# Last norm's gamma, beta and rotation combined into tables inside the run loop, with the small per-token spreads moved ahead of it

## The chip, the cores and the metric

The kernel runs on 1 core of one Trainium2 chip. The metric is device time in microseconds, median of the runs. A "run" in the text below is also the kernel's own word for a window of four batch rows that share an expert; to keep the two apart it is called a **window** here. Engines are named as in the profile: PE (TensorE), DVE (VectorE), ACT (ScalarE), POOL (GpSimd), SP (SyncE, which issues DMAs).

## The reference, cut to what matters

Input x is 32 x 32 x 128 (batch, sequence, features). Four layers follow each other:

```
x = L0(x, domain)      # adapter 128 -> 32 -> 128, expert per batch row, residual, layer norm
x = L1(x, expert)      # 128 -> 512 -> 128 with one of 8 experts per batch row, residual, layer norm
x = L2(x, condition)   # one of three MLPs per batch row, residual, layer norm * gamma + beta
x = L3(x, theta, phi)  # rotation of feature pairs, angles per batch row
# L2's end and L3, per token, v = x + out:
mu, var = mean(v), var(v)
z = (v - mu) * rsqrt(var + 1e-5) * gamma + beta
x0, x1, x2, x3 = z.reshape(.., 32, 4)
out = [x0*ct + x1*st, -x0*st + x1*ct, x2*cp + x3*sp, -x2*sp + x3*cp]
```

ct, st, cp, sp are the cosines and sines of theta and phi of that batch row.

## The kernel before, in words

The 1024 tokens are 8 tiles of 128 rows (t = 0 to 7, four batch rows each). **L0** works on all tiles at once and ends in x1T, features on partitions. Batch rows are then sorted by expert, and **L1** is a loop over NW = 14 windows. For window w PE does `up(w)` (8 passes of 128x128), `down(w-1)` (a transpose of xrT, then 8 passes) and `backT(w-3)`. DVE does in its iteration w: `norm_stats(w-1)` (st, mv), `scatter(w-3)` (x2T), in odd w a load of two window records into registers, `residual(w+1)` (xrT), `normalize(w-1)` (z). POOL turns mv into rstd between mv and z and then gathers the columns of window w+4 (xs). ACT does the gelu of `up`. `down(w+1)` and `backT(w-1)` wait for z of window w-1, as its bank of PSUM is used again.

**L2** works on two halves of 4 tiles, the second in two quarters. `last_layer(g)` leaves the centred sums of a group of tiles in PSUM. Then, per group: ACT squares and sums them (`l2_squares`), POOL raises to the power -0.5 (`rstd_of`), DVE multiplies by gamma (u), multiplies by rstd and adds beta (z), DVE multiplies two strided halves by sines (y_b), ACT two by cosines (y_a), and DVE adds (y); tile 0's sines and group 2's sums are POOL's. Finished tiles are stored as rows of 32 tokens by DMAs that SP or ACT issue, or by one indirect DMA of POOL (tiles 1, 5, 6).

Per-token values (three masks `holds`, eight angle columns `trig`, and the row number of each token) are spread from 32 batch rows to 128 partitions by three small PE products in window 1, between `up(1)` and `down(0)`. ACT copies two of them out of PSUM.

The order of work is written out by hand: each engine has its own block, and semaphores join them.

Of the kernel before, what the change touches and what calls it, by code (L numbers as in the profile page):

```python
# [33 lines left out]
P = 128  # L34
# [18 lines left out]
L0_WAITS = (1, 0, 5)  # L53
# [17 lines left out]
GROUPS_2 = ((0, 1), (2, 3), (4, 5), (6,), (7,))  # L71
LAST_BANK = (7, 0, 6, 2, 3)
POOL_SINES = 0
POOL_SUM = 2
# [7 lines left out]
QUARTER_OF = (0, 0, 1, 2, 2)  # L82
SP_ROWS = {0: range(BT), 2: range(BT), 3: range(BT), 7: range(BT - 1)}
ACT_ROWS = {4: range(BT), 7: range(BT - 1, BT)}
Y_COUNT = {0: 1, 1: 2, 2: 3, 3: 4, 6: 5, 7: 6}


def conditional_layers(nc, x, idx_domain, idx_expert, idx_cond, theta, phi,
# [5 lines left out]
    with ctx:  # L94
# [3 lines left out]
        def sem(name):  # L98
# [87 lines left out]
        trig = sb("trig", [P, 8, NT])  # L186
        holds = sb("holds", [P, 3, B])
# [31 lines left out]
        u2 = sb("u2", [P, NT, D])  # L219
        z2 = sb("z2", [P, NT, D])  # L220
        y_a = sb("y_a", [P, NT, D])
        y_b = sb("y_b", [P, NT, D])
# [20 lines left out]
        hold_r_ready, rank_order_psum, holds_ready, sines_r_ready = (  # L243
            sem("hold_r_ready"), sem("rank_order_psum"), sem("holds_ready"), sem("sines_r_ready"))
# [17 lines left out]
        z0T_psum, x1_ready = sem("z0T_psum"), sem("x1_ready")  # L262
# [13 lines left out]
        z2_ready, yb_ready, yb_dve_ready, y_ready, y_pool_ready = (  # L276
            sem("z2_ready"), sem("yb_ready"), sem("yb_dve_ready"), sem("y_ready"), sem("y_pool_ready"))
        ya_ready = sem("ya_ready")
# [4 lines left out]
        block = ctx.enter_context(nc.Block())  # L283

# [74 lines left out]
        def fours(v, t):  # L359

            return v.rearrange("p t (q f) -> p t q f", f=4)[:, t, :, :]

        def trig4(k, t):

            return trig[:, None, k:k + 4, t].to_broadcast([P, D // 4, 4])

        def pairs(v, t):

            return v.rearrange("p t (q a f) -> p t q a f", a=2, f=2)[:, t, :, :, :]

# [9 lines left out]
        def _(sp):  # L380
# [64 lines left out]
        def _(pe):  # L445
# [99 lines left out]
            for g, group in enumerate(GROUPS_0):  # L545
                pe.wait_ge(z0_ready[g], 1)
                for t in group:
                    last = T.transpose(z0T(t), z0[:, t, :], ident[:, :])
                last.then_inc(z0T_psum, 1)
                keep_warm(L0_WAITS[g], 2)  # L550

# [14 lines left out]
            def down(w, e):  # L566
                pe.wait_ge(xr_ready, w + 1)
                if w >= 2:
                    pe.wait_ge(z1_ready, w - 1)
# [15 lines left out]
            for w in range(NW):  # L585
                e_next = window_expert(ENG.PE, w)
                up(w)
                if w == 1:
                    pe.wait_ge(ld_vec2, 16 * 7)
                    T.transpose(bank[1][:, 0:NR - R_NR], vec_rows2[:, :], ident[0:NR - R_NR, 0:NR - R_NR])  # L590
                    pe.wait_ge(hold_r_ready, 1)
                    T.matmul(bank[1][:, P:P + 3 * B], ones[:, :], hold_r.rearrange("b c r -> b (c r)"),
                             start=True, stop=True)
                    pe.wait_ge(spread_ready, 1)
                    T.matmul(bank[1][:, 2 * P:2 * P + 8 * NT], to_rows.rearrange("b r s -> b (r s)"),
                             spread.rearrange("b k t -> b (k t)"), start=True, stop=True)
                    pe.wait_ge(spread_o_ready, 1)
                    T.matmul(bank[1][:, 3 * P:3 * P + NT], to_rows.rearrange("b r s -> b (r s)"),
                             spread_o[:, :], start=True, stop=True).then_inc(rank_order_psum, 1)
# [19 lines left out]
            def last_layer(g):  # L619
# [3 lines left out]
                pe.wait_ge(w_last_ready, 1)  # L623
                for t in GROUPS_2[g]:
# [39 lines left out]
        def _(act):  # L664
# [35 lines left out]
            V.activation(sines[:, 4:8:2], ang[:, 2:4], ACT.Sin)  # L700
            V.activation(sines[:, 5:8:2], ang[:, 2:4], ACT.Sin, scale=-1.0).then_inc(sines_ready, 1)
# [28 lines left out]
            for w in range(NW):  # L730
# [3 lines left out]
                for c in range(NC1):  # L734
# [3 lines left out]
                    if c % 2:  # L738
                        last.then_inc(gelu_done, 1)
                if w == 1:  # L740
                    act.wait_ge(rank_order_psum, 1)
                    V.copy(vecT[:, R_NR:], bank[1][:, 0:NR - R_NR]).then_inc(small_ready, 1)
                    V.copy(holds.rearrange("p c r -> p (c r)"), bank[1][:, P:P + 3 * B]).then_inc(holds_ready, 1)
                    V.copy(trig.rearrange("p k t -> p (k t)"), bank[1][:, 2 * P:2 * P + 8 * NT]).then_inc(trig_ready, 1)
# [33 lines left out]
            def l2_cosines(g):  # L778

                for t in GROUPS_2[g]:  # L780
                    act.wait_ge(z2_ready, t + 1)
                    for a in range(2):
                        last = V.activation(pairs(y_a, t)[:, :, a, :], pairs(z2, t)[:, :, a, :], ACT.Copy,  # L783
                                            scale=trig[:, 2 * a, t:t + 1])
                    last.then_inc(ya_ready, 1)

# [5 lines left out]
            l2_cosines(0)  # L792
# [3 lines left out]
            l2_cosines(1)  # L796
            for g in (2, 3, 4):
                l2_squares(g)
            l2_cosines(2)
            l2_cosines(3)  # L800
            order = {t: tile_rows(ENG.Activation, t, rows) for t, rows in ACT_ROWS.items()}
            act.wait_ge(y_pool_ready, 1)
            store_tile(act, 4, ACT_ROWS[4], order[4])
            act.wait_ge(y_ready, Y_COUNT[7])
            store_tile(act, 7, ACT_ROWS[7], order[7])


        @block.vector
        def _(dve):
# [124 lines left out]
            blocks = window_blocks(ENG.DVE, 0)  # L934
            dve.wait_ge(rstd_ready, 2)
# [50 lines left out]

            dve.wait_ge(x1_ready, 2)
            for j, c in zip(rest, cols):
# [3 lines left out]
            dve.wait_ge(tile_consts, 1)  # L992
            dve.wait_ge(order_c_ready, 1)
            V.scalar_tensor_tensor(spread_o[:, :], tile_less_rank[:, :], order_c[:, 0:1], of_tile[:, :], ALU.add, ALU.mult
                                   ).then_inc(spread_o_ready, 1)

            for w in range(NW):
# [6 lines left out]
                if w == 2:  # L1004
                    dve.wait_ge(trig_ready, 1)
                    V.tensor_scalar(token_i[:, :], bank[1][:, 3 * P:3 * P + NT], lane[:, 0:1], None, ALU.add
                                    ).then_inc(token_ready, 1)
# [21 lines left out]
            def l2_gamma(g):  # L1029
                dve.wait_ge(last_psum, g + 1)  # L1030
                dve.wait_ge(sumsq_ready, L0_SUMS + g + 1)
                dve.wait_ge(ld_rows, 32)
                for t in GROUPS_2[g]:
                    last = V.tensor_tensor(u2[:, t, :], tile2(t), g2r[:, :], ALU.mult)  # L1034
                return step(last)

            def l2_beta(g, gamma):
                dve.wait_ge(rstd_ready, L0_SUMS + g + 1)
                after(gamma)
                for t in GROUPS_2[g]:  # L1040
                    V.scalar_tensor_tensor(z2[:, t, :], u2[:, t, :], rstd[:, t:t + 1], be2r[:, :],  # L1041
# [247 lines left out]
```

## Time and profile before

| | us |
|---|---|
| median of 3 runs | 76.4 (76.25 to 77.38) |
| the profiled execution | 76.25 |
| its span on the core | 74.5 |
| PE busy | 66.0 (89%) |
| DVE busy | 48.8 (66%) |
| ACT busy | 46.3 (62%) |
| POOL busy | 45.3 (61%) |
| mean granted TensorE clock | 0.968 of full |

The span is the time from the first to the last instruction; the execution's time is 1.75 us longer. Busy shares are means over stages with different limits: L0 until about 20.7 us, the window loop until about 50, L2's products until 67.5, and then the last norm, the rotation and the stores until 74.5. To cost a change one has to read the stage in which it lies, and there what ended each wait.

### The profile page before, as it was taken

The numbers are of one execution on the slowest core, as the hardware profiler recorded it, in microseconds if no ns is written. First come the engines' busy times: TensorE is split into PE (matmuls) and PEld (weight loads), VectorE is DVE, ScalarE is ACT, GpSimd is POOL, SyncE is SP. The second block draws the span as 40 slices with busy tenths as digits, with TensorE's granted clock in tenths as the row PEclk, the third lists the DMA queues.
The fourth block names the chain that finished last, engine by engine and source line by source line (L and its number), as shares of the span: only waits on it lengthen the run. The fifth ranks groups of instructions, "written<-read, shape, count | busy, mean of one in ns | idle before, by whom it ended". The sixth has DMA issues, their size and how long they took to land.

```text
span 74.5 us, 2092 instructions
## 1 busy us (share of the span) xinstructions
PE 66.0 (89%) x482; PEld 57.6 (77%) x482; DVE 48.8 (66%) x177; ACT 46.3 (62%) x154; POOL 45.3 (61%) x146
## 2 busy tenths in 40 slices
PE   4999999999999999999999999999999999992000
PEld 4976596978889999999999999975447999991000
DVE  4998978572740456777777777766753096988920
ACT  0253699848799455666677766633737498697400
POOL 5994677165175277678888694442490085778870
PEclk9999999999999999999999999999999999999755
DMA  0690399997864366173435440000000000011132
GB/s 1 155 213 16 106 304 294 286 257 176 267 193 136 83 232 176 40 200 109 124 120 153 128 154 9 0 0 0 0 0 0 9 0 0 9 49 40 35 79 71
DMA packets 7924, 7.86 MB, mean 106 GB/s; under 512 B 1991, under 2 KB 5033, under 8 KB 7913
## 3 DMA queue, kind: packets, MB, share of 16 engines
q1 hardware_dynamic: 7156, 7.38, 35.2%
q10 hardware_dynamic: 660, 0.16, 1.3%
q0 software_dynamic: 96, 0.20, 0.9%
q8 instruction: 4, 0.07, 0.4%
q14 instruction: 8, 0.06, 0.3%
HBM read 7.21 MB, written 0.52 MB: 104 GB/s over the span
## 4 chain that ended last, share of the span: by engine, by line
PE 75%; DVE 8%; ACT 5%; issue 3%; POOL 3%; DVEq 2%; POOLq 0%
PE bank L561 17%; PE bank L574 17%; PE bank L611 8%; PE bank L453 5%; PE bank L497 3%; PE bank L502 2%; PE bank L466 2%; PE bank L571 2%; PE bank L582 2%; DVE y_b L1052 2%; DVE z L1041 2%; PE bank L616 2%; PE bank L617 2%; ACT y_a L783 1%; PE bank L534 1%
## 5 line engine op out<-in xcount | busy, mean ns | idle before, releaser
L736 ACT ACTIVATE hT<-bank,vecT 128x128 f32<-128x128 f32 x56 | 16.2, 368 | 8.5 <-PE bank L561 8.4
L561 PE MATMUL bank<-xs,wi_st 128*128 128x128 f32 x112 | 14.7, 276 | 0.2 <-POOL xs L1192 0.2
L574 PE MATMUL bank<-wo,hT 128*128 x112 | 14.8, 275 | 0.0
L561 PEld LDWEIGHTS bank<-xs,wi_st 128*128 128x128 f32 x112 | 13.5, 192 | 0.3 <-issue 0.3
L574 PEld LDWEIGHTS bank<-wo,hT 128*128 128x128 f32 x112 | 13.7, 192 | 0.0
L1192 POOL COPY xs<-x1T 128x32 f32 x54 | 8.9, 209 | 3.4 <-ACT x1T L726 2.4
L769 ACT ACTIVATE h<-bank,vecT 128x512 f32<-128x512 f32 (+1 forms) x13 | 7.5, 589 | 4.5 <-PE bank L611 3.2
L1207 POOL TENSOR_TENSOR rstd<-vpe,mhalf 128x1 f32<-128x1 f32 x14 | 8.1, 575 | 1.2
L453 PE MATMUL bank<-busy 128*128 128x128 f32 x44 | 7.7, 334 | 1.1 <-DVE busy L828 1.1
L1206 POOL TENSOR_SCALAR vpe<-mv 128x1 f32<-128x1 f32 x14 | 3.2, 226 | 8.9 <-DVE mv L961 8.9
L968 DVE TENSOR_SCALAR z<-bank,mv,rstd 128x128 f32<-128x128 f32 x14 | 5.7, 410 | 4.1 <-POOL rstd L1207 1.9
L453 PEld LDWEIGHTS bank<-busy 128*128 128x128 f32 x44 | 7.0, 243 | 1.2 <-DVE busy L828 1.1
L611 PE MATMUL bank<-x2T,w 128*128 128x512 f32 (+1 forms) x20 | 7.8, 507 | 0.0
L975 DVE TENSOR_SCALAR x2T<-bank,vecT 128x128 f32 x14 | 5.7, 410 | 2.4 <-PE bank L582 0.8
L1170 POOL TENSOR_TENSOR rstd<-sumsq,mhalf 128x2 f32<-128x2 f32 (+1 forms) x5 | 3.2, 644 | 5.2 <-ACT squares L774 5.2
L960 DVE BATCH_NORM_STATS2 st<-bank 128x6 f32<-128x128 f32 x14 | 4.1, 296 | 2.9 <-PE bank L574 2.8
L955 DVE TENSOR_SCALAR xrT<-xs,vecT 128x128 f32<-128x128 f32 x14 | 4.0, 287 | 1.9 <-issue 1.3
L611 PEld LDWEIGHTS bank<-x2T,w 128*128 128x128 f32 x20 | 3.6, 190 | 1.9 <-issue 1.7
L1226 POOL TENSOR_TENSOR h<-h,holds 128x512 f32<-128x512 f32 (+1 forms) x4 | 3.9, 995 | 1.5 <-ACT h L769 1.2
L783 ACT ACTIVATE y_a<-z,trig 128x64 f32<-128x64 f32 x14 | 3.9, 344 | 1.0 <-DVE z L1041 1.0
L1034 DVE TENSOR_TENSOR u<-bank,g2r 128x128 f32<-128x128 f32 x8 | 2.0, 286 | 3.8 <-ACT squares L774 3.0
L774 ACT ACTIVATE squares<-bank,root_eps 128x128 f32<-128x128 f32 x8 | 2.8, 357 | 1.7 <-PE bank L632 1.7
(192 smaller groups left out, 138.4 us busy)
## 6 DMA issues: line engine op xcount, KB each, us to landing
wi_st<-in_L_cond_Wi SPq DMA_DIRECT2D x14, 256.0 KB, 2.9
x_tok<-in_x SPq DMA_DIRECT2D x2, 256.0 KB, 3.9
out_x<-y SPq DMA_DIRECT2D x15, 16.0 KB, 1.4
w<-in_L_cond_w_sr SPq DMA_DIRECT2D x1, 128.0 KB, 3.6
w2s<-in_L_cond_w_sr SPq DMA_DIRECT2D x1, 128.0 KB, 3.0
out_x<-y ACTq DMA_DIRECT2D x5, 16.0 KB, 1.7
ew<-in_L_cond_expert_W ACTq DMA_DIRECT2D x1, 64.0 KB, 3.1
up_rows<-in_L_cond_up_W SPq DMA_DIRECT2D x1, 64.0 KB, 3.9
```

The costliest lines, as they stand in the source:

```text
L453: T.matmul(bank[b][:, 0:P], busy[:, :], busy[:, :], start=True, stop=True)
L561: last = T.matmul(up_chunk(w, c), wi_st[:, w % 3, c * P:(c + 1) * P], xs[:, w % NXS, :], start=True, stop=True)
L574: last = T.matmul(o, hT[:, w % 2, c * P:(c + 1) * P], wo[:, bass.ds(e, 1), c, :], start=False, stop=(c == NC1 - 1))
L611: T.matmul(bank[L2_BANK[h, k]][:, cols[0]:cols[1]], w1[:, k, :], x2T[:, h * HC + cols[0]:h * HC + cols[1]], start=True, stop=True).then_in ...
L736: last = V.activation(hT[:, w % 2, c * P:(c + 1) * P], up_chunk(w, c), ACT.Gelu, bias=vecT[:, bass.ds(e * NC1 + (R_BI + c), 1)])
L769: V.activation(dst, bank[L2_BANK[h, k]][:, cols], ACT.Gelu, bias=vecT[:, r:r + 1]).then_inc(l2_gelu, 1)
L783: last = V.activation(pairs(y_a, t)[:, :, a, :], pairs(z2, t)[:, :, a, :], ACT.Copy, scale=trig[:, 2 * a, t:t + 1])
L960: then(V.bn_stats(st1[:, w % 2, :], bank[6 + w % 2][:, 0:D]))
L968: V.tensor_scalar(z1[:, w % LAG, :], bank[6 + w % 2][:, 0:D], mv1[:, w % 2, 0:1], rstd1[:, w % 2, 0:1], ALU.subtract, ALU.mult).then_inc(z ...
L975: V.tensor_scalar(x2T[:, bass.ds(c, P)], bank[w % 2][:, 0:P], vecT[:, bass.ds(e + R_G1, 1)], vecT[:, bass.ds(e + R_BE1, 1)], ALU.mult, ALU ...
L1192: last = V.tensor_copy(xs[:, w % NXS, j * S:(j + 1) * S], x1T[:, bass.ds(c, S)])
L1207: V.tensor_tensor(rstd1[:, w % 2, :], vpe1[:, w % 2, :], mhalf[:, 0:1], ALU.pow).then_inc(rstd1_ready, 1)
```

## The change

What it does, in the order of the program:

- **Spreads.** The three small products move from between `up(1)` and `down(0)` to the end of L0, ahead of `up(0)`, and write side by side into bank 7. One ACT copy (128x168, after window 0's gelu) replaces two after window 1's. Five filler products of `keep_warm` ahead of `up(0)` become two. On DVE spread_o moves from behind window 0's residual to ahead of L0's z of tiles 5 and 7; on POOL spread moves from behind the gathers of windows 0 and 1 to ahead of them.
- **Tables.** In windows 3 to 12 DVE does one step more, between `residual` and `normalize`: five steps for tiles 0 to 3, five for tiles 4 to 7. They make turn = gamma times cosines and gamma times sines, and base = beta rotated. Each step is a tensor_tensor with 512 results per partition.
- **Last norm.** Per tile DVE now does one product of 256 (PSUM times turn), one sum of 128 with pairs swapped, and one multiply by rstd and add of base. ACT's cosines, POOL's sines and POOL's sums go.
- **Groups and stores.** Tiles 4 and 5 become groups of their own (bank 1 is used once more). ACT issues the stores of tile 4 and of half of tile 7, SP those of tiles 0, 2, 3 and of the other half of 7.

```diff
-L0_WAITS = (1, 0, 5)
+L0_WAITS = (1, 0, 0)
+LAST_WAIT = 2
-GROUPS_2 = ((0, 1), (2, 3), (4, 5), (6,), (7,))
-LAST_BANK = (7, 0, 6, 2, 3)
+GROUPS_2 = ((0, 1), (2, 3), (4,), (5,), (6,), (7,))
+LAST_BANK = (7, 0, 6, 1, 2, 3)
-SP_ROWS = {0: range(BT), 2: range(BT), 3: range(BT), 7: range(BT - 1)}
-ACT_ROWS = {4: range(BT), 7: range(BT - 1, BT)}
+SP_ROWS = {0: range(BT), 2: range(BT), 3: range(BT), 7: range(BT // 2)}
+ACT_ROWS = {4: range(BT), 7: range(BT // 2, BT)}
...
+        def angles(k, ts):
+            return trig[:, k:k + 4, ts].rearrange("p k t -> p t k")[:, :, None, :].to_broadcast([P, HALF, D // 4, 4])
+        def all_tiles(v):
+            return v.rearrange("p (q f) -> p q f", f=4)[:, None, :, :].to_broadcast([P, HALF, D // 4, 4])
+        def swapped(v):
+            return v.rearrange("p (m f) -> p m f", f=2)[:, :, ::-1]
...
+            spread_psum = bank[7][:, 2 * P:2 * P + 3 * B + 9 * NT]
+            pe.wait_ge(x1_even_ready, 1)
+            pe.wait_ge(hold_r_ready, 1)
+            T.matmul(spread_psum[:, 0:3 * B], ones[:, :], hold_r.rearrange("b c r -> b (c r)"), start=True, stop=True)
...
+            keep_warm(LAST_WAIT, 2)
...
+                if w == 0:
+                    act.wait_ge(rank_order_psum, 1)
+                    V.copy(by_token[:, :], bank[7][:, 2 * P:2 * P + 3 * B + 9 * NT]).then_inc(trig_ready, 1)
...
+            def table_step(n, ts):
+                if n == 0:
+                    dve.wait_ge(trig_ready, 1)
+                    dve.wait_ge(ld_rows, 32)
+                if n < 2:
+                    V.tensor_tensor(turn[:, ts, n, :].rearrange("p t (q f) -> p t q f", f=4),
+                                    all_tiles(g2r), angles(4 * n, ts), ALU.mult)
+                elif n < 4:
+                    dst = (base, be_sin)[n - 2]
+                    made.append(step(V.tensor_tensor(dst[:, ts, :].rearrange("p t (q f) -> p t q f", f=4),
+                                                     all_tiles(be2r), angles(4 * (n - 2), ts), ALU.mult)))
+                else:
+                    after(made[-1])
+                    flat = base[:, ts, :].rearrange("p t d -> p (t d)")
...
                 if w + 1 < NW:
                     residual(w + 1, blocks[w + 1][0])
+                if 3 <= w < 13:
+                    table_step((w - 3) % 5, slice((w - 3) // 5 * HALF, ((w - 3) // 5 + 1) * HALF))
                 if w >= 1:
                     normalize(w - 1)
...
+            def l2_turn(g):
+                dve.wait_ge(last_psum, g + 1)
+                dve.wait_ge(sumsq_ready, L0_SUMS + g + 1)
+                after(made[-1])
                 for t in GROUPS_2[g]:
+                    last = V.tensor_tensor(parts[:, t, :, :], tile2(t)[:, None, :].to_broadcast([P, 2, D]),
+                                           turn[:, t, :, :], ALU.mult)
+                    multiplied[t] = step(last)
+            def l2_sum(g):
...
+                    summed[t] = step(V.tensor_tensor(total[:, t, :].rearrange("p (m f) -> p m f", f=2),
+                                                     parts[:, t, 0, :].rearrange("p (m f) -> p m f", f=2),
+                                                     swapped(parts[:, t, 1, :]), ALU.add))
+            def l2_norm(g):
                 dve.wait_ge(rstd_ready, L0_SUMS + g + 1)
                 for t in GROUPS_2[g]:
+                    after(summed[t])
+                    V.scalar_tensor_tensor(y[:, t, :], total[:, t, :], rstd[:, t:t + 1], base[:, t, :],
+                                           ALU.mult, ALU.add).then_inc(y_ready, 1)
```

DVE in one window of the loop (w = 4), before; the rows run from the statistics of window 3 to its z:

```order
L960 BN_STATS st<-bank 128x6 [waits down_done]
L961 BN_AGGR mv<-st 128x2 [waits dstep]
L975 ISA [waits x2_ready,z1T_done]
L975 ISA
L975 TENSOR_SCALAR x2T<-bank,vecT 128x128
L955 ISA [waits down_done,xs_ready]
L955 TENSOR_SCALAR xrT<-xs,vecT 128x128
L968 TENSOR_SCALAR z<-bank,mv,rstd 128x128 [waits z1T_done,rstd1_ready,mv1_ready]
```

The same window after the change (turn is one of the tables, by_token holds the angles):

```order
L954 BN_STATS st<-bank 128x6 [waits down_done]
L955 BN_AGGR mv<-st 128x2 [waits dstep]
L969 ISA [waits x2_ready,z1T_done]
L969 ISA
L969 TENSOR_SCALAR x2T<-bank,vecT 128x128
L949 ISA [waits down_done,xs_ready]
L949 TENSOR_SCALAR xrT<-xs,vecT 128x128
L989 TENSOR_TENSOR turn<-g2r,by_token 128x4x128
L962 TENSOR_SCALAR z<-bank,mv,rstd 128x128 [waits z1T_done,rstd1_ready,mv1_ready]
```

One row is new, ahead of z, in each of ten windows; nothing else in the window moved.

PE around the first windows, before:

```order
L548 MATMUL bank<-ident,z 128x128 [waits z0_ready2]
L548 MATMUL bank<-ident,z 128x128
L453 MATMUL bank<-busy 128x128 x5
L328 TENSOR_LOAD win [waits win_ready]
L561 MATMUL bank<-xs,wi_st 128x128 [waits xs0_ready,xs_ready,ld_wi0]
L561 MATMUL bank<-xs,wi_st 128x128 x3
L328 TENSOR_LOAD win
L561 MATMUL bank<-xs,wi_st 128x128 [waits xs_ready,ld_wi1]
L561 MATMUL bank<-xs,wi_st 128x128 x3
L590 MATMUL bank<-ident,vec_rows 128x8 [waits ld_vec2]
L592 MATMUL bank<-hold_r,ones 128x96 [waits hold_r_ready]
L595 MATMUL bank<-spread,to_rows 128x64 [waits spread_ready]
L598 MATMUL bank<-spread_o,to_rows 128x8 [waits spread_o_ready]
L571 MATMUL bank<-ident,xrT 128x128 [waits xr_ready,ld_wo]
```

PE around the first windows, after:

```order
L544 MATMUL bank<-ident,z 128x128 [waits z0_ready2]
L544 MATMUL bank<-ident,z 128x128
L550 MATMUL bank<-hold_r,ones 128x96 [waits hold_r_ready,x1_even_ready]
L552 MATMUL bank<-spread,to_rows 128x64 [waits spread_ready]
L555 MATMUL bank<-spread_o,to_rows 128x8 [waits spread_o_ready]
L449 MATMUL bank<-busy 128x128 x2
L328 TENSOR_LOAD win [waits win_ready]
L568 MATMUL bank<-xs,wi_st 128x128 [waits xs0_ready,xs_ready,ld_wi0]
L568 MATMUL bank<-xs,wi_st 128x128 x3
L328 TENSOR_LOAD win
L568 MATMUL bank<-xs,wi_st 128x128 [waits xs_ready,ld_wi1]
L568 MATMUL bank<-xs,wi_st 128x128 x3
L599 MATMUL bank<-ident,vec_rows 128x8 [waits ld_vec2]
L580 MATMUL bank<-ident,xrT 128x128 [waits xr_ready,ld_wo]
```

The three products left the place between window 1's `up` and window 0's `down` and stand where fillers were.

## Rows read from the trace of the kernel before

**Rows 1.** The page: busy time of each engine.
```profile
PE 66.0 (89%) x482; PEld 57.6 (77%) x482; DVE 48.8 (66%) x177; ACT 46.3 (62%) x154; POOL 45.3 (61%) x146
```

**Rows 2.** Chain of waits, one window and the last backT: start us, us, what.
```profile
32.58 0.11 PE bank L582
32.69 0.89 PE bank L561 x8
33.58 0.11 PE bank L571
33.69 0.89 PE bank L574 x8
...
53.39 0.11 PE bank L582
```

**Rows 3.** Timeline of DVE: start us, us, line, names; the loop, and 52.47.
```profile
32.62 0.30 DVE L960 BATCH_NORM_STATS2 st<-bank 128x6 f32<-128x128 f32 x1
32.95 0.18 DVE L961 BATCH_NORM_AGGREGATE mv<-st 128x2 f32<-128x6 f32 x1
33.28 0.41 DVE L975 TENSOR_SCALAR x2T<-bank,vecT 128x128 f32 x1
33.87 0.30 DVE L955 TENSOR_SCALAR xrT<-xs,vecT 128x128 f32<-128x128 f32 x1 [0.18 <-issue]
34.20 0.41 DVE L968 TENSOR_SCALAR z<-bank,mv,rstd 128x128 f32<-128x128 f32 x1
34.62 0.30 DVE L960 BATCH_NORM_STATS2 st<-bank 128x6 f32<-128x128 f32 x1
...
35.61 0.28 DVE L955 TENSOR_SCALAR xrT<-xs,vecT 128x128 f32<-128x128 f32 x1
36.26 0.41 DVE L968 TENSOR_SCALAR z<-bank,mv,rstd 128x128 f32<-128x128 f32 x1 [0.38 <-issue]
...
52.47 0.41 DVE L968 TENSOR_SCALAR z<-bank,mv,rstd 128x128 f32<-128x128 f32 x1
```

**Rows 4.** Timeline of POOL in the same window.
```profile
33.53 0.56 POOL L1207 TENSOR_TENSOR rstd<-vpe,mhalf 128x1 f32<-128x1 f32 x1
34.05 0.65 POOL L1192 COPY xs<-x1T 128x32 f32 x4
```

**Rows 5.** Timeline of DVE: operations near in kind to the new ones.
```profile
52.80 0.68 DVE L982 TENSOR_TENSOR x2rT<-x2T,last_b 128x512 f32<-128x512 f32 x1
...
54.22 0.78 DVE L982 TENSOR_TENSOR x2rT<-x2T,last_b 128x512 f32<-128x512 f32 x1
...
67.66 0.61 DVE L1041 SCALAR_TENSOR_TENSOR z<-u,rstd,be2r 128x128 f32<-128x128 f32 x2 [0.27 <-POOL rstd L1170]
...
70.43 0.36 DVE L1055 TENSOR_TENSOR y_a<-z,trig 128x128 f32<-128x128 f32 x1
70.72 0.48 DVE L1069 TENSOR_TENSOR y<-y_a,y_b 128x128 f32<-128x128 f32 x2
```

**Rows 6.** Chain of waits at the end of L0 and at window 0's down.
```profile
17.77 0.35 DVEq L341
...
18.17 0.62 DVE z L937 x2
...
22.95 0.30 PE bank L592 x2
...
23.62 0.26 PE bank L571
```

**Rows 7.** Timelines of ACT, POOL and ACT's DMA queue at the end.
```profile
67.84 0.19 ACT L774 ACTIVATION_READ_ACCUMULATOR squares<-bank,root_eps 128x1 f32 x1
...
66.90 1.79 POOL L1170 TENSOR_TENSOR rstd<-sumsq,mhalf 128x2 f32<-128x2 f32 x3 [0.52 <-ACT squares L774]
...
71.45 0.96 POOL L1245 DMA_INDIRECT out_x<-y,token_i  x1 [0.30 <-DVE y L1069]
...
70.36 2.38 ACTq L357 DMA_DIRECT2D out_x<-y  x5
```

More of the change, by code:

```diff
@@ L218, in conditional_layers @@
         be2r = sb("be2r", [P, D])
[L219 to L222, printed above, removed]
+        turn = sb("turn", [P, NT, 2, D])
+        be_sin = sb("be_sin", [P, NT, D])
+        base = sb("base", [P, NT, D])
+        parts = sb("parts", [P, NT, 2, D])
+        total = sb("total", [P, NT, D])
         y = sb("y", [P, NT, D])
@@ L589, in _ @@
                     pe.wait_ge(ld_vec2, 16 * 7)
[L590 to L599, printed above, removed]
+                    T.transpose(bank[1][:, 0:NR - R_NR], vec_rows2[:, :], ident[0:NR - R_NR, 0:NR - R_NR]
+                                ).then_inc(rank_order_psum, 1)
                 if w >= 1:
@@ L1038, in l2_beta @@
+            def l2_norm(g):
                 dve.wait_ge(rstd_ready, L0_SUMS + g + 1)
-                after(gamma)
                 for t in GROUPS_2[g]:
-                    V.scalar_tensor_tensor(z2[:, t, :], u2[:, t, :], rstd[:, t:t + 1], be2r[:, :],
-                                           ALU.mult, ALU.add).then_inc(z2_ready, 1)
-            def l2_sines(g):
-                last = None
-                dve.wait_ge(trig_ready, 1)
-                for t in GROUPS_2[g]:
-                    if t != POOL_SINES:
-                        dve.wait_ge(z2_ready, t + 1)
-                        for f in range(2):
-                            last = V.tensor_tensor(pairs(y_b, t)[:, :, :, f], pairs(z2, t)[:, :, :, 1 - f],
-                                                   trig2(f, t), ALU.mult)
-                    if t == NT - 1:
-                        last = V.tensor_tensor(fours(y_a, t), fours(z2, t), trig4(0, t), ALU.mult)
-                if g == POOL_SUM:
-                    last.then_inc(yb_dve_ready, 1)
-                    return None
-                return step(last)
@@ L1061, in l2_sum @@
-            def l2_sum(g, sines):
-                for t in GROUPS_2[g]:
-                    if t < NT - 1:
-                        dve.wait_ge(ya_ready, t + 1)
-                    if t == POOL_SINES:
-                        dve.wait_ge(yb_ready, 1)
-                    else:
-                        after(sines)
-                    V.tensor_tensor(y[:, t, :], y_a[:, t, :], y_b[:, t, :], ALU.add).then_inc(y_ready, 1)
+                    after(summed[t])
+                    V.scalar_tensor_tensor(y[:, t, :], total[:, t, :], rstd[:, t:t + 1], base[:, t, :],
+                                           ALU.mult, ALU.add).then_inc(y_ready, 1)
@@ L1234, in _ @@
             mask(1, 0, 9, masked_0, QUARTERS[0])
[L1235 to L1242 removed]
             def scatter_tile(t):
+                pool.wait_ge(y_ready, t + 1)
                 V.indirect_dma_start(out_rows, bass.IndirectOffsetOnAxis(ap=token_i[:, t:t + 1], axis=0),
@@ L1248, in _ @@
             pool.wait_ge(token_ready, 1)
[L1249 removed]
             scatter_tile(1)
[L1251 removed]
+            rstd_of(L0_SUMS + 1, GROUPS_2[1])
+            mask(1, 0, 12, masked_0, QUARTERS[1])
+            for g in range(2, len(GROUPS_2)):
                 rstd_of(L0_SUMS + g, GROUPS_2[g])
[L1253 to L1257 removed]
             scatter_tile(5)
[L1259 removed]
             scatter_tile(6)
```

162 lines of the change are left out of this document (66 added, 96 removed).

## The prediction, made before the changed kernel was run

> **What bounds the kernel now.** I read the page first. PE is busy 89% of the span and DVE 66% [rows 1], which says that PE is the bound somewhere, not everywhere. The chain of waits then shows where. In the window loop every piece of the chain is PE's: 0.11 + 0.89 + 0.11 + 0.89 = 2.00 us a window with no gap [rows 2]. At the end of the program PE is no part of the chain: it runs over ACT, POOL, DVE and the stores. So a saving counts in full only in the tail and where PE itself is relieved, and added work in the loop is free only while it fits into 2.00 us.
>
> Does it fit? Here the mean of 66% misleads, and the timeline of DVE has to be read window by window [rows 3]. A window starts with st. In the first kind (odd, with the load of two window records) xrT starts 33.87 - 32.62 = 1.25 us after st, in the other kind 35.61 - 34.62 = 0.99. Then z starts 1.58 (34.20 - 32.62) or 1.64 (36.26 - 34.62) after st, because it needs POOL's rstd, which ends at 33.53 + 0.56 = 34.09 [rows 4]. z ends at about 34.61 and the next st starts at 34.62. DVE idles for some tenths ahead of z and hardly anywhere else: that gap is all the room that a step between xrT and z has.
>
> **The table steps.** The nearest row is x2rT, also a tensor_tensor with 512 results, 0.68 us [rows 5]. What an operation adds to a stream of others is less than its duration: two y of 0.28 take 0.48 together, so the second starts 0.20 after the first, 0.08 before its end [rows 5]. So a step takes 0.60, z takes 0.41 - 0.08 = 0.33 and xrT (0.28) takes 0.20.
> By the Trainium skill ("VectorE: DVE Perf Modes", "The DRAIN you can't avoid") the next operation does not start until the pipe is empty. That would make a step 0.68 and the result 0.8 us later (77.5); the pair of y speaks against it, so I leave it out.
>
> A window with a step then takes 0.99 + 0.20 + 0.60 + 0.33 = 2.12 us in even windows and 1.25 + 0.20 + 0.60 + 0.33 = 2.38 in odd ones, against PE's 2.00. The excess is 0.12 and 0.38, five times each: 2.5 us over windows 3 to 12. To that I add 0.05 a step for POOL's gather, which runs at 34.05 to 34.70 [rows 4], that is inside the step: 3.0 in all. (Beside POOL's masks x2rT took 0.78 instead of 0.68 [rows 5]; the gather covers about half of a step.)
>
> Not all of it reaches PE. z of one window is first needed by the down two windows later: the z that ends at 34.61 is needed at 33.58 + 2.00 = 35.58, the one that ends at 36.67 at 37.58 [rows 2, 3]. DVE may fall 0.9 us behind before PE waits. From there DVE sets the pace, and PE loses 3.0 - 0.9 = 2.1 us. At the end of the loop 0.3 more goes: the last z ended at 52.88 and was needed at 53.39 [rows 2, 3], a margin of 0.5 where the lag is 0.9, and with no step in the last window DVE makes up a tenth. **Loop: +2.4.**
>
> Bounds of a step: 0.60 is the floor, as 512 results cannot take less than x2rT's. The ceiling comes from y_a, the only tensor_tensor of before that reads four angle columns with a stride: the next operation starts 0.29 after it (70.43 to 70.72) instead of 0.20 [rows 5]. If that is a price per element, a step of 512 costs 0.33 more, 0.93. I take the low value because y_a is a single event and the step is nearer in size to x2rT.
>
> **Ahead of the loop.** The three spreading products and the wait behind them lie on the chain from 22.95 to 23.62, 0.67 us [rows 6]. They go from there, window 0's down follows directly, and its gelu is done. At their new place fillers stood, ahead of an `up(0)` that waits for the gather, so they cost nothing there: a filler is two passes of 0.11 (of `up`, 8 passes take 0.89 [rows 2]), five were 1.1 us, and three products of 0.67 with two fillers of 0.44 are 1.1 again. ACT's copy slips in where window 1's gelu has a margin. DVE's spread_o, a tiny operation, now stands between the loads at 17.77 and the z at 18.17, both on the chain [rows 6]: +0.1. POOL's spread falls into an idle time and frees the gathers. **-0.6.** With down(0) 0.7 earlier the weights of window 4 become the next thing that could be late, by at most a few tenths.
>
> **The tail.** Tile 7's squares end at 67.84 + 0.19 = 68.03 [rows 7], and this moves only with PE. Before, the last y ended at 70.72 + 0.48 = 71.20 [rows 5]. Now DVE does turn (256 results, between 0.20 for 128 and 0.60 for 512: 0.33; its result is there 0.45 later), sum (0.32 with its wait), then the norms of tiles 6 and 7 (0.61 for a pair of such operations [rows 5]): 68.05 + 0.45 + 0.32 + 0.61 = 69.43, 1.77 earlier. Its rstd is ready by 66.90 + 1.79 = 68.69 [rows 7]. A tile takes DVE about 1.1 us and PE 0.9, so DVE is little behind when tile 7 comes. Then the stores. ACT's five took 2.38 from 70.36, 0.51 apart [rows 7]; now six start at 68.2 and the last ends at 71.1 instead of 72.74: 1.65 earlier. POOL's two indirect ones start behind rstd at 69.0 and, 1.0 each with 0.3 between, the last ends at 71.3 instead of 72.41 [rows 7]: 1.15 earlier. The slowest of three ways decides, between 1.15 and 1.77. **-1.4.**
> Nothing is said for the earlier groups: all of their work lies beside PE.
>
> **Sum** against the profiled execution, 76.25: + 2.4 - 0.6 - 1.4 = + 0.4, which is 76.65. That execution is 0.15 under the median of 76.4. I forecast 76.7.
>
> **The rivals.**
> *The loop absorbs the steps.* If the step hides in DVE's wait for rstd and in lag that PE never sees, only the gains are left: 76.25 - 0.6 - 1.4 = 74.25. For it speaks the busy share of 66% [rows 1] and the 0.9 of slack; against it that the sum of pieces passes 2.00 in both kinds of window and that ten follow each other.
> *The angle reads are slow.* Eight of the ten steps read four strided columns; at 0.33 more each that is + 2.6, and 79.3. For it y_a, against it that it is one row; the y_b, which read two strided columns, show nothing of the kind. It decides as soon as a step passes about 0.75. This is the case on the other side: DVE in the loop, at 2.5 us a window.
> *POOL and DVE get in each other's way.* If each step meets the gather or rstd and one of them waits, at 0.2 a step instead of 0.05, that is + 1.5, and 78.2. For it speaks that the overlap is certain, since the gather starts at 34.05 [rows 4]; against it that x2rT lost only 0.10 beside a POOL operation that covered all of it.
> The Trainium skill ("GPSIMD Engine Reference", "Key points") says that POOL shares its SBUF interfaces with VectorE and contends with operations there that have two SBUF inputs. x2rT at 0.78 agrees in kind; x2T and z, which read PSUM, are no such operations and the table steps are.
> *The tail gives nothing*, because POOL's scatters or the queues end as late as now: 76.65 + 1.4 = 78.05.
>
> **How the numbers follow.** Chances: forecast 0.53, with its own range 75.9 to 77.6 (the floor of a step and 1.77 in the tail on one side; 0.1 more a step on the other); steps absorbed 0.14; slow angle reads 0.13; POOL's contention 0.15; no gain in the tail 0.05. A measurement of this kernel tells 2% from no change, which is 74.9 to 77.9 around the median. Faster: the absorbed case and a sliver of the forecast, 0.15. Slower: nearly all of the last three, 0.31. Within: 0.54. The range leaves out the absorbed case and the upper half of the slow reads: 75.0 to 79.2.
>
> **What would show it.** In the profile of the changed kernel: table steps of 0.68 to 0.75 us; z following them at once, with no wait for rstd; windows of 2.1 and 2.4 us in turn and gaps on PE ahead of L580 from about window 6 or 7 on, with DVE's z named as releaser; down(0) straight behind the transpose of vec_rows; the last y about 1.8 us behind the last squares' start. It is wrong if PE runs at 2.00 us through the loop (absorbed), if steps take 0.9 or more (slow reads), if they take 0.7 where POOL rests and 0.9 beside it (contention), or if the last indirect store ends more than 4 us behind tile 7's squares.

## The result, and the profile after

| | before | after |
|---|---|---|
| median, same chip | 76.51 us (76.25 to 77.38, 4 runs) | 80.78 us (80.25 to 81.33, 4 runs) |
| ratio | | 1.054 [1.048, 1.060] |
| profiled execution | 76.25 us | 81.1 us |
| its span | 74.5 us | 79.3 us |

The change makes the kernel 5.4% slower. 76.7 was forecast, with a range that ended at 79.2.

Some executions of most kernels lie over 1.5% above its fastest (among them the profiled ones of no_table_steps, 76.07, and scatter_behind_rstd, 81.41), and the medians and ratios of the experiments below leave them out.

The page of the changed kernel, its span, its busy times, the shares of the chain that ended last, and the group of POOL's gather copies (busy us, mean ns | idle before):

```profile
span 79.3 us, 2055 instructions
...
PE 69.3 (87%) x476; PEld 58.1 (73%) x476; DVE 56.0 (71%) x174; ACT 42.6 (54%) x139; POOL 50.1 (63%) x143
...
PE 38%; DVE 30%; issue 10%; POOL 10%; DVEq 3%; POOLq 3%; ACT 2%
...
L1194 POOL COPY xs<-x1T 128x32 f32 x54 | 14.6, 312 | 3.4 <-ACT x1T L729 2.4
```

DVE has 56.0 us of work where it had 48.8 [rows 1], and has come into the chain with 30%, from 8%. Why shows in one window of its timeline (start us, us, engine, line, operation), the same kind of window as the second in [rows 3]:

```profile
41.83 0.28 DVE L954 BATCH_NORM_STATS2 st<-bank 128x6 f32<-128x128 f32 x1
42.15 0.18 DVE L955 BATCH_NORM_AGGREGATE mv<-st 128x2 f32<-128x6 f32 x1
42.48 0.41 DVE L969 TENSOR_SCALAR x2T<-bank,vecT 128x128 f32 x1
42.80 0.27 DVE L949 TENSOR_SCALAR xrT<-xs,vecT 128x128 f32<-128x128 f32 x1
43.00 1.05 DVE L989 TENSOR_TENSOR turn<-g2r,by_token 128x512 f32<-128x512 f32 x1
43.96 0.41 DVE L962 TENSOR_SCALAR z<-bank,mv,rstd 128x128 f32<-128x128 f32 x1
44.29 0.29 DVE L954 BATCH_NORM_STATS2 st<-bank 128x6 f32<-128x128 f32 x1
```

xrT, step and z stand back to back and the next st follows: 44.29 - 41.83 = 2.46 us for a window in which PE has 2.00 us of work. POOL's rstd is not what z waits for, as it ends at 43.36:

```profile
42.79 0.57 POOL L1205 TENSOR_TENSOR rstd<-vpe,mhalf 128x1 f32<-128x1 f32 x1
```

The step takes 1.05 us, not 0.68. So do all eight that read angles; the two that do not (the sums) take 0.68. By form, the L989 and half of the L993 steps are (us, mean ns):

```profile
L989 DVE TENSOR_TENSOR turn<-g2r,by_token 128x512 f32<-128x512 f32 x4 | 4.2, 1048 | 0.0
L993 DVE TENSOR_TENSOR base<-be2r,by_token 128x512 f32<-128x512 f32 x2 | 2.2, 1078 | 0.0
```

The chain of waits in that window runs over POOL and then DVE where [rows 2] had PE alone; its end is shown. PE's waits name the releaser (what waits <- for what: us in all, times, longest):

```profile
43.40 0.65 DVE turn L989
44.05 0.33 DVE z L962
...
44.52 0.30 PE bank L580
```
```profile
PE bank L580 <- DVE z L962: 2.0, 5, 0.5
```

**Where the 4.8 us of the two spans went.** I compare the same events in both profiled executions.

- *Ahead of everything that was changed: +0.8.* In the chain, the first pair of L0's `pick` products took 0.92 us before (at 4.87) and 1.73 us after; from the second pair on the two run alike again. In the ten other executions profiled here this row lies anywhere from 0.94 to 1.98, whatever the kernel. So it is a matter of the execution; what sets it is open. It may be why medians scatter by half a microsecond, but only profiled executions show this row.
- *Ahead of the loop: -0.5.* down(0) starts at 23.95 instead of 23.62 [rows 6]: + 0.33, of which + 0.81 is the start.
- *The loop: +5.5.* The products of L2's first half end, and the next begin, at 64.51 instead of 58.72 (rows below), 40.56 us after down(0) starts instead of 35.10. In both kernels this stretch holds the same 5.2 us of L2, so the difference is the loop's. The ten windows with steps take 25.6 us (st at 29.08 to st at 54.69). 0.4 of them are an idle time of 0.53 ahead of x2T in window 10, for which the profile names no releaser; all five kernels with a step in each of ten windows have it there, and the kernel before does not.
- *The tail: -1.0.* From there to the end 14.8 us instead of 15.8.

```profile
23.95 0.26 PE bank L580
...
64.51 0.43 PE bank L617 x2
```
```profile
58.72 0.43 PE bank L616 x2
```
```profile
48.05 0.41 DVE L969 TENSOR_SCALAR x2T<-bank,vecT 128x128 f32 x1 [0.53 <-issue]
```

Since the start differs from execution to execution, I also give below, for every kernel, the **rest**: the span less the start of the second pair of those products. It is from one execution each, and from spans rounded to 0.1. Beside it stands the **loop**: from the start of down(0) to the end of the products of L2's first half, as above. Before: 74.5 - 6.23 = 68.3. After, from the second of these rows of its chain: 79.3 - 7.03 = 72.3, so + 4.0, beside + 4.3 between the medians. (The rows of the change:)

```profile
4.87 1.73 PE bank L462 x2
...
7.03 0.86 PE bank L462 x2
```

### The profile page after: what moved, and what is told of

It is laid out like the page before. It is cut to its first block, busy times and chain, and to the rows that moved or that the text cites. A ratio compares the mean times of both kernels' runs of the same rounds, so it can differ in the third digit from the quotient of the medians.

```text
span 79.3 us, 2055 instructions
## 1 busy us (share of the span) xinstructions
PE 69.3 (87%) x476; PEld 58.1 (73%) x476; DVE 56.0 (71%) x174; ACT 42.6 (54%) x139; POOL 50.1 (63%) x143
## 4 chain that ended last, share of the span: by engine, by line
PE 38%; DVE 30%; issue 10%; POOL 10%; DVEq 3%; POOLq 3%; ACT 2%
PE bank L449 6%; DVE z L962 5%; POOL rstd L1205 4%; DVE turn L989 3%; PE bank L462 3%; PE bank L612 3%; DVE st L954 3%; DVE parts L1050 3%; POOL vpe L1204 3%; POOLq L328 3%; PE bank L493 3%; DVE base L993 3%; PE bank L568 2%; PE bank L583 2%; PE bank L498 2%
## 5 line engine op out<-in xcount | busy, mean ns | idle before, releaser
L1194 POOL COPY xs<-x1T 128x32 f32 x54 | 14.6, 312 | 3.4 <-ACT x1T L729 2.4
L583 PE MATMUL bank<-wo,hT 128*128 x112 | 15.6, 282 | 0.0
L568 PE MATMUL bank<-xs,wi_st 128*128 128x128 f32 x112 | 14.8, 277 | 0.0
L449 PE MATMUL bank<-busy 128*128 128x128 f32 x38 | 7.1, 346 | 1.1 <-DVE busy L818 1.1
L449 PEld LDWEIGHTS bank<-busy 128*128 128x128 f32 x38 | 6.3, 251 | 1.2 <-DVE busy L818 1.1
L1168 POOL TENSOR_TENSOR rstd<-sumsq,mhalf 128x1 f32<-128x1 f32 (+1 forms) x6 | 3.7, 620 | 4.2 <-ACT squares L778 4.2
L580 PE MATMUL bank<-ident,xrT 128*128 128x128 f32 x14 | 4.1, 294 | 2.4 <-DVE z L962 2.0
L1050 DVE TENSOR_TENSOR parts<-bank,turn 128x256 f32<-128x256 f32 x8 | 3.2, 418 | 3.7 <-ACT squares L778 3.0
L1224 POOL TENSOR_TENSOR h<-h,by_token 128x512 f32<-128x512 f32 (+1 forms) x4 | 4.5, 1141 | 0.7 <-ACT h L773 0.7
```

The lines of the kernel that those rows point to most:

```text
L449: T.matmul(bank[b][:, 0:P], busy[:, :], busy[:, :], start=True, stop=True)
L568: last = T.matmul(up_chunk(w, c), wi_st[:, w % 3, c * P:(c + 1) * P], xs[:, w % NXS, :], start=True, stop=True)
L583: last = T.matmul(o, hT[:, w % 2, c * P:(c + 1) * P], wo[:, bass.ds(e, 1), c, :], start=False, stop=(c == NC1 - 1))
L1050: last = V.tensor_tensor(parts[:, t, :, :], tile2(t)[:, None, :].to_broadcast([P, 2, D]), turn[:, t, :, :], ALU.mult)
L1194: last = V.tensor_copy(xs[:, w % NXS, j * S:(j + 1) * S], x1T[:, bass.ds(c, S)])
```

## The experiments

Each was timed beside the kernel before on one chip: the first four experiments on one, those from stride_8_bytes to gaps_and_queues on a second, the last two on a third. The ratio is the one on record and not the quotient of the two medians. "Rest" and "loop" are worked out as above.

| kernel | median us (runs) | ratio to before [95%] | rest us | loop us |
|---|---|---|---|---|
| before | 76.48 to 76.71 | 1 | 68.3 | 35.10 |
| the change | 80.78 (4) | 1.054 [1.048, 1.060] | 72.3 | 40.56 |
| neighbour_angles | 77.61 (9) | 1.015 [1.011, 1.020] | 69.4 | 37.65 |
| no_table_steps | 75.06 (5) | 0.980 [0.973, 0.987] | 66.9 | 35.10 |
| spreads_moved_only | 76.06 (12) | 0.994 [0.990, 0.999] | 67.7 | 35.09 |
| scatter_behind_rstd | 80.05 (4) | 1.046 [1.039, 1.054] | 72.1 | 40.58 |
| stride_8_bytes | 77.46 (1) | | 69.4 | 37.62 |
| stride_16_bytes | 81.22 (1) | | 72.4 | 40.64 |
| steps_in_gaps | 75.58 (2) | | 67.6 | 35.81 |
| gaps_and_queues | 75.75 (7) | 0.984 [0.978, 0.990] | 67.2 | 35.84 |
| gaps_again | 75.14 (4) | 0.984 [0.975, 0.993] | 66.8 | 35.43 |
| tail_interleaved | 75.13 (4) | 0.980 [0.971, 0.988] | 66.6 | 35.44 |

**neighbour_angles.** The only thing that differs from the change is how the angles lie: the four columns that a step reads are next to each other (4 bytes apart) instead of 8 tiles (32 bytes) apart. Theory S: the spacing makes a step cost 1.05. The rivals: any step costs that there, because POOL works beside it, or because its innermost run is only four elements long. Both are the same in this kernel.

```diff
-trig = by_token[...].rearrange("p (k t) -> p k t", t=NT)
+trig = by_token[...].rearrange("p (t k) -> p k t", k=8)
-spread = sb("spread", [B, 8, NT])
+spread = sb("spread", [B, NT, 8])
```

> The changed kernel with the eight angle columns of a tile side by side (tile outer, column inner) in place of one column every 8 numbers; nothing else differs. Theory S, the strided read is what makes eight of the ten steps 1.04 us instead of 0.68: all ten steps take 0.68, windows fall by 0.36 eight times, and the time by 2.9 us to about 77.9. Theory C, POOL's gather beside the steps is the cause: steps stay at 1.04 and the time at 80.8. Theory F, a form with four short inner elements is slow whatever the stride: as C.

77.61 us, 3.2 less than the change; the loop is 2.9 shorter. DVE by form, and the timelines of DVE and POOL in one window:

```profile
L989 DVE TENSOR_TENSOR turn<-g2r,by_token 128x512 f32<-128x512 f32 x4 | 2.7, 684 | 0.0
```
```profile
33.82 0.30 DVE L949 TENSOR_SCALAR xrT<-xs,vecT 128x128 f32<-128x128 f32 x1 [0.18 <-issue]
34.02 0.73 DVE L993 TENSOR_TENSOR base<-be2r,by_token 128x512 f32<-128x512 f32 x1
34.67 0.40 DVE L962 TENSOR_SCALAR z<-bank,mv,rstd 128x128 f32<-128x128 f32 x1
```
```profile
34.00 1.12 POOL L1194 COPY xs<-x1T 128x32 f32 x4
```

The steps are at 0.68, the duration of x2rT [rows 5], and z follows 0.65 after the step's start. Theory S holds, and both rivals fall. The POOL row says who pays for the encounter: four gather copies take 1.12 us where [rows 4] had 0.65, while the steps beside them keep 0.684 (turn) or lose some hundredths (base, 0.73).

**no_table_steps.** The steps are left out of the loop, and turn and base are filled with constants once, so gamma, beta and the rotation are not computed; all else is the change. It separates the loop's loss from everything else.

```diff
-                if 3 <= w < 13:
-                    table_step((w - 3) % 5, ...)
...
             mask_2(0, 5)
+            V.memset(turn[:, :, :, :], 1.0)
+            made.append(step(V.memset(base[:, :, :], 0.0)))
```

> The changed kernel without its ten table steps; the tables are filled with constants by two memsets on DVE at the start of L2, where it idles for 3 us, so the output leaves out gamma, beta and the rotation. Theory L, the steps in the loop are the whole loss: the windows fall back to 2.0 us and what is left are the gains ahead of the loop and in the tail, 0.4 and 1.0 by the trace of the changed kernel, so 76.5 - 1.4 = 75.1. Rival: part of the loss lies elsewhere (the new tail, the new wait of down(1) on the spread values), then 76 or more.

75.06 us: without its steps the change is a gain of 2%, and the loop is as long as before. All of the loss is the steps, 5.7 us by the medians, 5.4 by the rest and 5.5 in the loop. With neighbour_angles beside it, ten steps of 0.68 cost 77.61 - 75.06 = 2.55 us (2.5 by the rest, 2.55 in the loop), and the 32-byte spacing another 3.2 (2.9 in the loop).

**spreads_moved_only.** The kernel before with the first part of the change alone: products, copies and DVE's and POOL's small operations moved ahead of the first window.

```diff
-L0_WAITS = (1, 0, 5)
+L0_WAITS = (1, 0, 0)
+LAST_WAIT = 2
...
+            keep_warm(LAST_WAIT, 2)
```

> The kernel before with the first part of the change alone: spreads ahead of the first window, one ACT copy, two fillers in place of five, spread_o ahead of L0's z. By the prediction -0.6 (down(0) 0.67 earlier, spread_o 0.1 later): 75.9. By the trace of the changed kernel spread_o costs 0.3 and down(0) comes 0.7 earlier: 76.1. Rival: the gain is taken back by a later wait (weights of window 4): 76.5.

The ratio is 0.994 [0.990, 0.999]: 0.4 us, 0.5 by the rest. It leaves for the new norm and stores 66.9 - 67.7 = -0.8 (medians: 75.06 - 76.06 = -1.0).

**scatter_behind_rstd.** POOL's rows at the end of the change (start us, us, [idle before]):

```profile
68.80 1.24 POOL L1236 DMA_INDIRECT out_x<-y,token_i  x1 [1.73 <-DVE y L1067]
70.08 0.73 POOL L1168 TENSOR_TENSOR rstd<-sumsq,mhalf 128x2 f32<-128x2 f32 x1
...
74.63 1.06 POOL L1236 DMA_INDIRECT out_x<-y,token_i  x1 [0.18 <-issue]
76.18 0.96 POOL L1236 DMA_INDIRECT out_x<-y,token_i  x1 [0.49 <-DVE y L1067]
```

The indirect store of tile 1 stands ahead of the rstd of tiles 2 and 3, whose sums are complete at 68.93. rstd starts 1.15 later than it could, y of these tiles with it, and DVE reaches the last four tiles late. Theory Q: this queue costs part of the tail.

```diff
-            scatter_tile(1)
             rstd_of(L0_SUMS + 1, GROUPS_2[1])
             mask(1, 0, 12, masked_0, QUARTERS[1])
+            scatter_tile(1)
```

> The changed kernel with POOL's first indirect store (tile 1) moved behind the rstd and the mask of the next group. Theory Q, that store held up rstd of tiles 2 and 3 by 1.1 us and with it DVE's whole queue in the tail: y of tile 7 comes up to 1.0 earlier and the time falls to about 79.9. Rival: DVE's own work per tile (1.1 us against PE's 0.9) sets the tail, or POOL's last two stores do: 80.6 to 80.9.

The medians fall by 0.7 (80.78 to 80.05), with intervals of the ratio that overlap, but the rest only by 0.2. From the end of tile 7's squares to the end of POOL's last indirect store it is 3.2 us instead of 3.3, and tile 7's product starts 0.9 after the squares instead of 1.06. So the store's place in the queue is worth 0.1 to 0.2 of the time, and the profiled execution gives no reason for the rest of the 0.7; theory Q, with 0.9, was mostly wrong, and its rival nearer.

**stride_8_bytes and stride_16_bytes.** Where between 4 and 32 bytes does the price begin? In the first an unused column stands behind each angle; in the second the four tiles of a half stand between two angles.

```diff
+... "p (t k u) -> p u k t", k=8, u=2)[:, 0]          # 8 bytes apart
```
```diff
+... "p (a k b) -> p k a b", a=2, k=8)                # 16 bytes apart
```

> Mechanism of the slow read: as neighbour_angles, but the four columns 8 bytes apart (every second number, the others unused); with the layout of the change they are 32 bytes apart. If any stride costs: steps of 1.04 us. If the cost grows with the distance: between 0.68 and 1.04. If only wide distances cost: 0.68.

> As stride_8_bytes, with the columns 16 bytes apart (the four tiles of a half beside each other). If any stride costs: 1.04; if it grows with the distance: more than at 8 bytes; if only 32 bytes and more cost: 0.68.

By form, first at 8 bytes, then at 16:

```profile
L989 DVE TENSOR_TENSOR turn<-g2r,by_token 128x512 f32<-128x512 f32 x4 | 2.7, 684 | 0.0
```
```profile
L989 DVE TENSOR_TENSOR turn<-g2r,by_token 128x512 f32<-128x512 f32 x4 | 4.2, 1060 | 0.0
```

8 bytes cost nothing (77.46, rest 69.4 as with neighbours), 16 cost as much as 32 (81.22, rest 72.4). Each time is from one run, but the step durations and the loops (37.6 and 40.6) say the same. It is a jump between 8 and 16 bytes, not a price that grows with the distance. The Trainium skill ("SBUF — State Buffer", "Door 1: The DMA port swizzle") says that SBUF has lines of 16 bytes, that at least two accesses to a line are needed for full bandwidth, and that each crossing to another line costs. These two runs agree: at 8 bytes two columns share a line, at 16 none do. The same place gives 4 float32 as how far one can stride for free; here a stride of 4 float32 cost 0.38 us a step, and the measurement decides.

**steps_in_gaps.** Angles as neighbours, and the steps placed by need: tiles 0 to 3 in the even windows, where DVE has 2.00 - (0.99 + 0.20 + 0.33) = 0.48 of room for a step that adds 0.60, the others in the idle time of DVE at the beginning of L2.

```diff
-                if 3 <= w < 13:
+                if w >= 4 and w % 2 == 0:
+                    table_step((w - 4) // 2, slice(0, HALF))
...
+            table_step(0, slice(HALF, NT))
             mask_2(0, 5)
+            for n in range(1, 5):
+                table_step(n, slice(HALF, NT))
```

> The changed kernel with neighbouring angle columns and the ten steps placed where the profile shows room: tiles 0 to 3 in windows 4, 6, 8, 10 and 12 (the even ones, without the load of window records), tiles 4 to 7 at the start of L2, one ahead of the first mask and four behind it. Theory L with the slack of 0.9 us: an even window with a step is 2.12 us against PE's 2.00, five of them fall 0.6 behind, which PE never sees; four steps are 2.4 us in an idle time of 3.0. So the time is that without steps, 75.2 to 75.4. Rival: there is no slack and every excess counts, or the L2 steps delay the masks: 75.8 to 76.3.

75.58 us (two runs), 2.0 under neighbour_angles, where 75.2 to 75.4 was expected. The loop is 0.7 longer than without steps. The timelines of DVE and POOL and, last, the chain show where:

```profile
54.28 0.95 DVE L976 TENSOR_TENSOR x2rT<-x2T,last_b 128x512 f32<-128x512 f32 x1
55.15 1.53 DVE L989 TENSOR_TENSOR turn<-g2r,by_token 128x512 f32<-128x512 f32 x1
56.61 0.68 DVE L1039 TENSOR_TENSOR h<-h,by_token 128x512 f32<-128x512 f32 x1
```
```profile
53.27 2.87 POOL L1227 TENSOR_TENSOR h<-h,by_token 128x512 f32<-128x512 f32 x2 [0.61 <-ACT h L773]
```
```profile
55.15 1.53 DVE turn L989
56.68 0.61 DVE h L1039
...
57.34 0.49 PE bank L631 x2
```

The one step ahead of the mask stands beside POOL's masks, which read two SBUF operands as it does, and takes 1.53 us instead of 0.68. DVE's own mask waits behind it, and PE for the mask. The steps behind the mask are not in the chain.

**gaps_and_queues.** The same with scatter_behind_rstd's edit, and with spread_o behind L0's z of tiles 5 and 7.

```diff
+            last.then_inc(z0_ready[1], 1)
+            V.scalar_tensor_tensor(spread_o[:, :], ...)
```

> As steps_in_gaps, and POOL's store of tile 1 behind the next rstd and mask, and spread_o behind L0's z of tiles 5 and 7 in place of ahead of it. By theory Q 0.7 less (as that move alone gave 80.8 to 80.1), by the chain at the end of L0 0.3 less: 74.3. Rival: at this pace POOL's two last indirect stores end the program whatever DVE does: 75.0.

75.75 us, where 74.3 was expected; the medians show no gain over steps_in_gaps (75.58, two runs). The rest is 0.4 less: down(0) comes 0.2 earlier (16.72 us after the second pair of first products instead of 16.93), and POOL's last store ends 3.2 instead of 3.3 after tile 7's squares. The loop is as long as there (35.84), and the step of 1.53 us is still in it.

**gaps_again.** That step moves into window 13, where there was none. Theory P: it was the loss.

```diff
+                if w == 13:
+                    table_step(0, slice(HALF, NT))
...
-            table_step(0, slice(HALF, NT))
             mask_2(0, 5)
```

> As gaps_and_queues, but the step that stood ahead of L2's first mask stands in the last window (13) of the loop, where xrT is not made and DVE waits 0.6 us for rstd. In steps_in_gaps that step took 1.53 us instead of 0.68, beside POOL's masks, and held up DVE's own mask. Theory P, this collision is what made the placed steps cost 1 us: time 0.8 to 1.0 under gaps_and_queues, 74.9. Rival: the steps in the even windows cost it, then 75.7 as before.

The medians, 75.75 and 75.14 on two chips with the same ratio, do not settle P. The loop does in part: it falls from 35.84 to 35.43, so the collision cost 0.4, half of what P asked for. The rest falls by as much, from 67.2 to 66.8, level with 66.9 without any steps. But the loop is still 0.3 longer than without steps; the two queue edits in this kernel paid for that.

**tail_interleaved.** In the last tiles the norm of one goes behind the turn of the next, so that DVE does not stand between a sum and its norm (the calls in their order, without their prefix l2_).

```diff
-norm(2) turn(3) sum(3) norm(3) turn(4) sum(4) turn(5) sum(5) norm(4) norm(5)
+turn(3) norm(2) sum(3) turn(4) norm(3) sum(4) turn(5) norm(4) sum(5) norm(5)
```

> As gaps_again, with the last tiles' operations on DVE in another order: the next tile's product stands between the norm's product and its sum's waits (turn, norm of the tile before, sum), so that no operation follows directly on the one it waits for. Theory T, DVE's 1.1 us a tile against PE's 0.9 set the tail: it becomes 0.8, tile 7's y comes right behind its squares and the time falls by 0.7 to 1.0 to 74.1. Rival: POOL's two indirect stores end the program and take no notice: no change from gaps_again.

75.13 us, 2% under the kernel before, interval [0.971, 0.988], and level with gaps_again (75.14). Its end, DVE and then POOL:

```profile
69.28 0.35 DVE L1069 SCALAR_TENSOR_TENSOR y<-total,rstd,base 128x128 f32<-128x128 f32 x1
```
```profile
68.24 0.55 POOL L1172 TENSOR_TENSOR rstd<-sumsq,mhalf 128x1 f32<-128x1 f32 x1 [0.21 <-ACT squares L778]
68.97 1.12 POOL L1240 DMA_INDIRECT out_x<-y,token_i  x1 [0.18 <-DVE y L1069]
70.40 0.96 POOL L1240 DMA_INDIRECT out_x<-y,token_i  x1 [0.30 <-issue]
```

The last y now ends at 69.63, 1.5 us behind the last squares instead of 2.2 in gaps_again. But POOL's two indirect stores start only behind the last rstd and end at 71.36, 3.2 behind the squares in both kernels. So the rival came true: DVE's order at the end decides nothing, and the 0.7 to 1.0 expected did not come.

## Why the prediction was wrong, point by point

**What bounds the kernel: right.** Work in the loop is free only inside 2.00 us, and DVE had no room for ten steps. no_table_steps and neighbour_angles price that at 2.55 us.

**The step's price: the term that failed.** The prediction took 0.60 added for each of the ten. Measured from a step's start to z's it is 0.96 (43.00 to 43.96) for the eight with angles; only for the two sums, and for all ten once the angles are neighbours, is it 0.60 to 0.65. The sum of a window was sound, as one sees by putting 0.96 into it. Odd windows become 1.25 + 0.20 + 0.96 + 0.33 = 2.74 and even ones 2.48, four of each, beside 2.38 and 2.12 for the two with a sum: 25.4 us, and 25.6 were measured, with the 0.4 ahead of x2T in window 10 in them.

The row that told it was at hand. y_a, the one operation before with four strided columns, held up its successor by 0.29 instead of 0.20 [rows 5]. Four times 0.09, for 512 results instead of 128, is 0.36 a step (the prediction wrote 0.33), and 0.36 came. I set it aside as a single event and took the row nearest in *size*. It should have been the row nearest in *access*: size scales by arithmetic, an access pattern does not. The Trainium skill ("SBUF — State Buffer", "Door 1: The DMA port swizzle") would also have spoken for the dearer price.

**From the windows to PE's loss: right by luck.** With steps of 0.68 the loop cost 2.55 (37.65 against 35.10), and 2.4 was forecast. Three smaller errors hide in that. DVE's ten windows took 22.69 us in neighbour_angles (st at 28.15 to st at 50.84) where PE has 20.0, and PE lost 2.55 of the 2.69: it got back 0.1, not the 0.6 (0.9 of slack less 0.3 at the end) that the prediction allowed. POOL's 0.05 a step, 0.5 in all, did not show: less the 0.4 in window 10 the windows are 22.3, under the 22.5 of the sum without POOL. And those 0.4 were not foreseen.

**The rival "the angle reads are slow" is what happened,** at a chance of 0.13 and 79.3 us. The profiled execution, 81.1, is 1.8 above that: 0.8 is its start, 0.5 the loop (most of it the 0.4 in window 10), 0.1 the spreads, 0.4 the tail. Its point of decision, a step above 0.75, was also right. Cutting off the upper half of the very case that the nearest access pattern spoke for put the result outside the range.

**"POOL and DVE get in each other's way": not in the loop, for DVE.** The encounter came and POOL paid: gather copies average 312 ns in the change, 265 in neighbour_angles (12.0 us in all) and 209 with no steps, the value of before. PE did not notice, as it waited for z. The Trainium skill ("GPSIMD Engine Reference", "Key points"), by which the two engines contend when DVE reads two SBUF operands, fits this. Where POOL too reads two operands, in L2, DVE lost as well, up to 0.85 us on one step (steps_in_gaps).

**DVE waits until its pipe is empty: no.** z starts 0.96 after a step of 1.05, 0.09 before its end. The sentence of the Trainium skill ("VectorE: DVE Perf Modes", "The DRAIN you can't avoid") that the prediction weighed would have z at 44.05 in the window shown. The same section of the Trainium skill says that a next operation that is not held starts earlier, and the trace agrees with that. It was rightly left out.

**Ahead of the loop: nearly right.** -0.6 was forecast, -0.5 read in the trace of the change, and -0.4 to -0.5 measured in spreads_moved_only. The mis-sized piece is spread_o, +0.1 in the sum. In the chain of the change it is

```profile
18.57 0.35 DVEq L341
...
19.05 0.21 DVE spread_o L927
19.27 0.09 DVE z L931
```

z starts 0.35 after the load's row ends at 18.92, where it followed by 0.05 before [rows 6]: + 0.3. The relief of down(0), 0.67 in the sum, was then about 0.8. Moving spread_o back behind z gave 0.2 (gaps_and_queues).

**The tail: right in kind, -1.4 forecast against -1.0.** All counted from the end of tile 7's squares (68.03 before, 73.83 after), POOL's last indirect store ends 3.3 after it instead of 4.4, a gain of 1.1 for the 1.15 forecast; ACT's stores gained 1.3 for 1.65; the last y 0.8 for 1.77. There were two errors. The sum took 1.4, a middle value, where the slowest way, 1.15, decides. And "DVE is little behind when tile 7 comes" was false. Its rows in the change, behind ACT's row at the end of tile 7's squares:

```profile
73.64 0.19 ACT L778 ACTIVATION_READ_ACCUMULATOR squares<-bank,root_eps 128x1 f32 x1
```
```profile
71.13 0.96 DVE L1067 SCALAR_TENSOR_TENSOR y<-total,rstd,base 128x128 f32<-128x128 f32 x2
...
74.23 0.42 DVE L1050 TENSOR_TENSOR parts<-bank,turn 128x256 f32<-128x256 f32 x1
...
74.89 0.42 DVE L1050 TENSOR_TENSOR parts<-bank,turn 128x256 f32<-128x256 f32 x1
...
75.55 0.61 DVE L1067 SCALAR_TENSOR_TENSOR y<-total,rstd,base 128x128 f32<-128x128 f32 x2
```

Tile 7's turn starts 1.06 after its squares. The pace of 1.1 us a tile was forecast; that DVE began it late, behind an indirect store on POOL and beside a mask of POOL (the pair of y took 0.96, the last one 0.61), was not. It decided little: scatter_behind_rstd and tail_interleaved brought DVE forward, and counted from the squares POOL's last store ended 0.1 earlier in both than in the change.

**Open.** Why y_b of before, with two columns 64 bytes apart, shows no such price: it took 0.216 us at least for 64 results, and 1.04 ns a result, from 0.684 for 512 and 0.284 for 128, makes 0.217. By the rule of lines it should pay. Nothing here was run on it, so the runs show the price between 8 and 16 bytes and not its cause. Open too is what DVE waits for in window 10, and what makes the start differ. And the few tenths by which the last four kernels differ in their medians are less than what one start adds to another, so which of their edits earned what is told by single executions alone.

## What to carry to other kernels

Price a new operation by the row with the same access pattern, even if it is one short event, and scale that by size; if two rows disagree, the dearer one belongs inside the range. Before a small table goes into a broadcast operand of a hot VectorE operation, lay it out so that the values read one after the other are at most 8 bytes apart: here that one rearrangement was worth 3.2 us of 80.8. And put added work where the window has room and no engine with two SBUF operands stands beside it, rather than in every window in turn.

## What the runs showed of the hardware

- A float32 tensor_tensor on DVE with 512 results whose second operand walks through four columns takes 0.684 us with the columns 4 or 8 bytes apart, and 1.05 to 1.06 us at 16 or 32 bytes.
- Beside such an operation, POOL's four small copies took 1.12 us instead of 0.65, and DVE lost at most 0.05. Beside POOL's tensor_tensor with two SBUF operands, DVE's took 1.53 us instead of 0.68, and POOL's pair took 2.87.
- POOL's indirect store keeps POOL busy for 0.96 to 1.33 us, mostly with 0.2 to 0.5 of idle time ahead of it, longer than an rstd of 0.55 to 0.73; moving one of them behind an rstd gave 0.1 to 0.2 us.
- The first pair of products behind the loads took from 0.92 to 1.98 us in twelve executions of programs that do the same work up to there.
